# Values projected once per chunk, and the experts' layers issued two by two, in the second part of an attention and mixture-of-experts kernel

**Profile.** One profiled execution on the slowest core, in us unless ns is written; L12 is line 12 of the kernel. 1 busy time (PEld: TensorE's weight loads), 2 busy tenths in 40 slices (PEclk: granted clock), 3 DMA queues, 4 the chain that ended last, 5 costly groups with the idle time before them and its releaser, 6 DMA issues. The chain is left out here.

```text
span 1783.2 us, 51398 instructions
## 1 busy us (share of the span) xinstructions
PE 1668.0 (94%) x16594; PEld 1416.5 (79%) x16594; DVE 1462.1 (82%) x4986; ACT 1162.1 (65%) x3347; POOL 945.2 (53%) x1255
## 2 busy tenths in 40 slices
PE   5999999999999999999999964999999999999997
PEld 4788888888788887888888843888888888888896
DVE  5888888888888888888888845788888888888884
ACT  3878787787877878788787742455555455545552
POOL 2776776767766676676766731233333333333322
PEclk9999999999999999999999996999999999999998
DMA  5333333233332333323333210000000000000010
GB/s 184 76 76 83 79 80 80 74 83 76 80 80 73 83 78 80 78 74 83 77 78 80 72 39 24 2 19 19 20 20 19 20 19 20 19 20 19 20 25 13
DMA packets 104695, 100.00 MB, mean 56 GB/s; under 512 B 20705, under 2 KB 70754, under 8 KB 104290
## 3 DMA queue, kind: packets, MB, share of 16 engines
q1 hardware_dynamic: 103680, 96.79, 21.2%
q10 hardware_dynamic: 866, 1.26, 0.2%
HBM read 22.47 MB, written 8.39 MB: 17 GB/s over the span
## 5 line engine op out<-in xcount | busy, mean ns | idle before, releaser
L370 ACT ACTIVATE probs<-scores,neg_max 128x256 f32<-128x256 f32 (+1 forms) x1024 | 422.9, 437 | 72.3 <-DVE neg_max L488 69.5
L294 POOL TENSOR_TENSOR qk<-turned_ab,swapped_b 128x512 f32<-128x512 f32 x256 | 328.0, 1281 | 158.0 <-DMA swapped_b<-turned_ab 133.3
L477 DVE SCALAR_TENSOR_TENSOR turned_ab<-qk_p,bqk_sb,turn_sb 128x512 f32<-128x512 f32 x512 | 359.0, 743 | 58.4 <-PE qk_p L593 57.6
L488 DVE CUSTOM_DVE_ANT_0 scores<-scores,mask_sb 128x256 f32<-128x256 f32 (+1 forms) x1024 | 328.8, 394 | 66.5 <-PE scores L630 66.3
L357 ACT ACTIVATE probs_T<-turned_p 128x768 f32<-128x768 f32 x256 | 209.4, 818 | 94.5 <-PE turned_p L641 92.0
L593 PE MATMUL qk_p<-x_hl,w_hl 128*128 128x256 f32 x1536 | 252.3, 300 | 16.6 <-DVE turned_ab L477 9.8
L968 ACT ACTIVATE mid<-up 128x512 f32<-128x512 f32 x256 | 149.6, 607 | 168.3 <-PE up L1195 163.1
L1204 PEld LDWEIGHTS down<-w_sb,mid 128*128 128x128 f32 x2048 | 248.5, 193 | 11.9 <-ACT mid L968 1.7
L301 POOL TENSOR_TENSOR probs<-probs,inv 128x256 f32<-128x256 f32 x256 | 157.4, 615 | 178.5 <-DVE inv L496 176.3
L1204 PE MATMUL down<-w_sb,mid 128*128 128x128 f32 x2048 | 250.5, 276 | 1.3 <-DVE acc L1050 1.3
L593 PEld LDWEIGHTS qk_p<-x_hl,w_hl 128*128 128x128 f32 x1536 | 200.8, 192 | 52.0 <-issue 23.3
(11 more groups left out here) (114 smaller groups left out, 2722.6 us busy)
## 6 DMA issues: line engine op xcount, KB each, us to landing
swapped_b<-turned_ab SPq DMA_DIRECT2D x1024, 64.0 KB, 2.0
x_in<-in_x SPq DMA_DIRECT2D x32, 128.0 KB, 2.2
x_res<-in_x SPq DMA_DIRECT2D x32, 128.0 KB, 2.3
x<-x_new SPq DMA_DIRECT2D x32, 128.0 KB, 1.9
xb<-x SPq DMA_DIRECT2D x16, 256.0 KB, 3.1
xr<-x SPq DMA_DIRECT2D x16, 256.0 KB, 3.0
out<-fin SPq DMA_DIRECT2D x64, 64.0 KB, 1.8
w_sb<-in_w SPq DMA_DIRECT2D x2, 1024.0 KB, 8.2
```

Of the source, the lines that this page charges most:

```text
L294: pool.tensor_tensor(qk[row.parity][:, side, 2 * j:2 * j + 2, :], turned_ab[n % 4][:, 0, :, :], swapped_b[n % 4][:, :, :], ALU.add).then_i ...
L370: last = act.activation(probs[u % 4][:, h, at:at + keys], scores[u % 2][:, h, at:at + keys], ACT.Exp, scale=-1.0, bias=neg_max[u % 4][:, t ...
L477: last = dve.scalar_tensor_tensor(out=turned_ab[n % 4][:, :, c, :], in0=part, scalar=bqk_sb[:, col:col + 1], in1=turn_sb[:, side, :, :], o ...
L488: last = dve.tensor_tensor_reduce(s, s, mask_sb[:, COLS - keys:COLS], -1.0, 3.0e38, ALU.add, ALU.min, neg_max[u % 4][:, t, h:h + 1])
```

**Old kernel.**

- time, median of 3 runs: 1785.79 us (1785.11 to 1785.85)
- the profiled execution: 1784.98 us, its span 1783.2 us
- TensorE, matmuls: 1668.0 us busy, 94% of the span
- VectorE: 1462.1 us, 82%
- ScalarE: 1162.1 us, 65%
- GpSimd: 945.2 us, 53%
- mean granted clock of TensorE: 0.985

**Computes.**

```python
hn = layernorm(x, ln1_w, ln1_b)
q, k, v = jnp.split(hn @ in_proj_w.T + in_proj_b, 3, axis=-1)      # 16 heads of 8
scores = jnp.einsum('sbnd,tbnd->bnst', q, k) / np.sqrt(HEAD_DIM)   # causal over the 32 rows
attn = jnp.einsum('bnst,tbnd->sbnd', softmax(scores), v).reshape(s, b, h)
x1 = x + attn @ out_proj_w.T + out_proj_b
hn2 = layernorm(x1, ln2_w, ln2_b).reshape(s * b, h)
rp = jax.nn.softmax(hn2 @ router_w.T, axis=-1)                     # 8 experts, the best 2 kept
gates = jnp.sum(jax.nn.one_hot(topi, E) * topw[..., None], axis=1)
hmid = gelu(jnp.einsum('th,ehf->tef', hn2, w1))
y = jnp.einsum('tef,efh->th', hmid * gates[:, :, None], w2)
```

**Change tried.** It acts on `second_part`, its weights and the host's layout of them. The values of a chunk are projected by one matmul with 512 columns, with the features on the partitions, in an order of features that the host prepares. VectorE transposes them in blocks of 32, and ScalarE copies each of four blocks of partitions into its place in `v_x`, whose other places were set to zero once. The mask and its load go away.

TensorE issues the first layers of experts 0 and 1, 2 and 3, 4 and 5, 6 and 7 together, and after each pair the second layers of the pair before; those of experts 6 and 7 of a chunk come in the next step, behind the first layers of experts 0 and 1 of the chunk behind it. There are four `mid` buffers in place of two. VectorE's gates move with them. The scores go in two halves with the transposes `t2` between them, the exponential goes in two halves, VectorE's routing steps come earlier, and on ScalarE the last head of `k_x` comes ahead of the gelu of expert 7. The diff, cut to its core:

```diff
-        mid = [sb(f"mid{i}", [128, 2, TOK]) for i in range(2)]
+        mid = [sb(f"mid{i}", [128, 2, TOK]) for i in range(4)]
+        v_T = sb("v_T", [128, TOK])
-        USES = [(f"s{j}", 0, s_less, 4, j + 1) for j in range(4)]
-        USES += [("t2", -1, hn2_copied, 1, 1), ("logits", -1, route, 11, 2)]
-        USES += [(f"v{j}", 0, v_spread, 4, j + 1) for j in range(4)]
+        USES = [("s0", 0, s_less, 4, 1), ("s1", 0, s_less, 4, 2), ("t2", -1, hn2_copied, 1, 1),
+                ("s2", 0, s_less, 4, 3), ("s3", 0, s_less, 4, 4), ("logits", -1, route, 11, 2), ("v", 0, v_turned, 1, 1)]
...
 # GpSimd
+            pool.memset(v_x[:, :, :], 0.0)
...
 # ScalarE: gelu, place_values, step
-                        wait(act, down_ready, m.count(8, e - 1))
-                    act.activation(mid[e % 2][:, half, :], up[half][:, :], ACT.Gelu).then_inc(mid_ready, 1)
+                        wait(act, down_ready, m.count(8, e - 3))
+                    act.activation(mid[e % 4][:, half, :], up[half][:, :], ACT.Gelu).then_inc(mid_ready, 1)
+            def place_values(i, heads):
+                act.wait_ge(v_turned, i.count(1, 1))
+                wait(act, o_ready, i.count(1, 0))
+                for n in heads:
+                    of = slice(32 * n, 32 * n + 32)
+                    act.activation(v_x[of, :, :].rearrange("p c (g n f) -> p n (c g) f", g=4, n=4)[:, n, :, :],
+                                   v_T[of, :].rearrange("p (a f) -> p a f", f=HD2), ACT.Copy).then_inc(v_spread, 1)
...
                     if k == 0 and i.exists():
-                        act.wait_ge(s_less, i.count(4, 4))
                         wait(act, p_step, i.count(4, 0))
-                        act.activation(p_exp[:, :, :, :], s_sub[:, :, :, :], ACT.Exp, scale=HD2 ** -0.5).then_inc(p_ready, 1)
+                        for half in range(2):
+                            of = slice(half * CC // 2, (half + 1) * CC // 2)
+                            act.wait_ge(s_less, i.count(4, 2 * half + 2))
+                            act.activation(p_exp[:, of, :, :], s_sub[:, of, :, :], ACT.Exp, scale=HD2 ** -0.5).then_inc(p_ready, 1)
+                    if k == 7 and nxt.exists():
+                        spread(nxt, 1, (3,))
                     if m.exists():
                         gelu(m, k)
+                    if k == 4 and i.exists():
+                        place_values(i, range(4))
...
 # VectorE: step
                         if i.exists():
                             less_maxima(i)
-                        if t.exists():
-                            gate(t, 7)
                         if m.exists():
                             router_math(m, 0)
+                        if t.exists():
+                            gate(t, 6)
+                            gate(t, 7)
                     if k == 1 and i.exists():
 (p_sum)
+                    if k == 1 and m.exists():
+                        router_math(m, 1)
+                    if k == 1 and i.exists():
 (p_inv, p_exp)
-                    if k == 1 and m.exists():
-                        router_math(m, 1)
-                    if k >= 1 and m.exists():
-                        gate(m, k - 1)
+                    if k in (3, 5, 7) and m.exists():
+                        gate(m, k - 3)
+                        gate(m, k - 2)
                     if k == 3 and nxt.exists():
-                        normalise(xb[nxt.parity], mv1, root1[:, 1, :], y0[nxt.parity])
                         normalise(xb[nxt.parity], mv1, root1[:, 6, :], z1).then_inc(ln1, 1)
+                        normalise(xb[nxt.parity], mv1, root1[:, 1, :], y0[nxt.parity]).then_inc(ln1, 1)
-                    if k == 3 and i.exists():
-                        for j in range(4):
-                            dve.tensor_tensor(v_x[:, 4 * j:4 * j + 4, :], bank[BANK[f"v{j}"]][:, :].rearrange("p (c f) -> p c f", c=4),
-                                              vm_sb[:, :].unsqueeze(1).to_broadcast([128, 4, D]), ALU.mult).then_inc(v_spread, 1)
                     if k == 2 and i.exists():
+                        dve.wait_ge(v2_ready, i.count(1, 1))
+                        wait(dve, v_spread, i.count(4, 0))
+                        dve.transpose(v_T[:, :], bank[BANK["v"]][:, :]).then_inc(v_turned, 1)
 (p_T)
...
 # TensorE: step
-                            for j in range(4):
-                                (the scores of bank s{j})
+                            score(i, (0, 1))
                         if m.exists():
                             transposes("t2", z2, lambda: pe.wait_ge(ln2, m.count(4, 4)), t2_ready, m, i)
-                        if t.exists():
-                            second(t, 7)
+                        if i.exists():
+                            score(i, (2, 3))
 (logits)
-                    if m.exists():
+                    if k % 2 == 0 and m.exists():
                         first(m, k)
+                        first(m, k + 1)
+                    if k == 0 and t.exists():
+                        second(t, 6)
+                        second(t, 7)
                     if k == 0 and i.exists():
-                        for j in range(4):
-                            for n in range(4):
-                                tokens = ROWS * (4 * j + n)
-                                for g in range(4):
-                                    last = pe.matmul(bank[BANK[f"v{j}"]][32 * g:32 * g + 32, n * D:(n + 1) * D],
-                                                     hnT[:, tokens:tokens + ROWS], win_sb[:, 2 * D:3 * D],
-                                                     start=True, stop=True)
-                            last.then_inc(v2_ready, 1)
-                    if k >= 1 and m.exists():
+                        wait_bank(pe, "v", i)
+                        pe.matmul(bank[BANK["v"]][:, :], win_sb[:, 2 * D:3 * D], hnT[:, :], start=True, stop=True).then_inc(v2_ready, 1)
+                    if k in (2, 4, 6) and m.exists():
+                        second(m, k - 2)
                         second(m, k - 1)
                     if k == 5 and nxt.exists():
 (t1, o, q and k as before; r behind k == 6 as before)
```

More of the change, by code:

```diff
@@ L721, in __init__ @@
         self.hm_sb = sb("hm_sb", [128, 2, 4])
-        self.vm_sb = sb("vm_sb", [128, D])
         self.m32_f = sb("m32_f", [128, 16, ROWS])
@@ L730, in load @@
                          (self.bin_sb[:, :], n["b_in2"]), (self.ln_sb[:, :], n["ln_cols"]), (self.win_sb[:, :], n["w_in2"]),
-                         (self.vm_sb[:, :], n["value_mask"]), (self.bo2_sb[:, :], n["b_out2"]), (self.wo2_sb[:, :], n["w_out2"]),
+                         (self.bo2_sb[:, :], n["b_out2"]), (self.wo2_sb[:, :], n["w_out2"]),
                          (self.router_sb[:, :], n["router"]), (self.tri_sb[:, :, :], n["tri"]), (self.w1_sb[:, :, :], n["w1"]),
@@ L736, in wait_loaded @@
     def wait_loaded(self, engine):
-        engine.wait_ge(self.loaded, 16 * 13)
+        engine.wait_ge(self.loaded, 16 * 12)
 def second_part(nc, x1, out, weights):
@@ L754, in second_part @@
         router_sb, w1_sb, w2_sb, id_sb = weights.router_sb, weights.w1_sb, weights.w2_sb, weights.id_sb
-        hm_sb, vm_sb, m32_f, tri_sb = weights.hm_sb, weights.vm_sb, weights.m32_f, weights.tri_sb
+        hm_sb, m32_f, tri_sb = weights.hm_sb, weights.m32_f, weights.tri_sb
         w1_hl = sb("w1_hl", [D, 2, EXPERTS, FF], F32R)
@@ L823, in second_part @@
         v2_ready = sem("v2_ready")
+        v_turned = sem("v_turned")
         v_spread = sem("v_spread")
@@ L892, in step @@
                 if nxt.exists():
-                    wait(sp, ln1, (nxt + -2).count(3, 3))
+                    wait(sp, ln1, (nxt + -2).count(4, 4))
                     sp.dma_start(xb[nxt.parity][:, :, :], x1_chunks[nxt.number()]).then_inc(xb_loaded[nxt.parity], 16)
@@ L933, in step @@
                 if nxt.exists():
-                    pool.wait_ge(ln1, nxt.count(3, 2))
+                    pool.wait_ge(ln1, nxt.count(4, 2))
                     root(mv1[:, :, 1], root1, ln1_root, nxt, 7)
@@ L945, in step @@
                     pool.tensor_tensor(root1[:, 6, :], root1[:, 5, :], root1[:, 1, :], ALU.mult).then_inc(ln1_root, 1)
-                    pool.wait_ge(ln1, nxt.count(3, 3))
+                    pool.wait_ge(ln1, nxt.count(4, 4))
                     pool.tensor_tensor(y0[nxt.parity][:, :, :], y0[nxt.parity][:, :, :],
@@ L994, in step @@
                     if k == 0 and i.exists():
-                        act.wait_ge(s_less, i.count(4, 4))
                         wait(act, p_step, i.count(4, 0))
-                        act.activation(p_exp[:, :, :, :], s_sub[:, :, :, :], ACT.Exp, scale=HD2 ** -0.5).then_inc(p_ready, 1)
+                        for half in range(2):
[4 more added lines that the diff above has]
+                        spread(nxt, 1, (3,))
                     if m.exists():
                         gelu(m, k)
+                    if k == 4 and i.exists():
+                        place_values(i, range(4))
```

(79 more changed lines are left out.)

**Predicted.** TensorE set the pace before; afterwards a ring through three in-order engines would: 34 + 6.5 + 7, about 48 us a chunk against 42, 6 us times 16, about 100 us more. Predicted 1885 us, range 1835 to 1920.

**Outcome.** Slower: a run takes 7.7% more time than it did.

The changed kernel takes 1923.57 us (median of four runs, 1920.52 to 1928.44) against 1785.82 us: a ratio of 1.0774, 95% interval 1.0750 to 1.0797, slower by 138 us. Its profiled execution took 1922.61 us, with a span of 1920.5 us.

A forecast was written before the change was run, and what follows sets the result against it.

The forecast's parts named there:

- the ring: Second part: new orders chain three in-order engines in a cycle of waits, about 48 us a chunk, about 100 us more overall.
- TensorE sets the pace: Second part before the change: TensorE is busy 477.5 of 500 us, its gaps issue, not waits for other engines.
- up to 45 us if nothing else happens: Value matmuls on TensorE: 64 become one, 2.8 us less work a chunk, up to 45 us over 16 chunks.
- both links: VectorE's gates of experts 6 and 7 ahead of its softmax sums, about 6.5 us; output projection behind two second layers, some 7.
- 34 + 6.5 + 7 is about 48 us a chunk against 42: Second part, per chunk: VectorE's work plus two idle stretches against the old chunk time, 6 us more, times 16 chunks.
- the 7 us that VectorE was to idle for the output projection: VectorE idles some 7 us more a chunk because the attention's output projection stands behind two second layers on TensorE.
- 34: VectorE's own work a chunk after the change: from 36 us, without the 2.48 us masking, plus a short transpose.
- 6.5: VectorE's idle us before the gates of experts 6 and 7: exponential, table load, gelu, first layer, second layer and hand-overs.
- The 42: Second part before the change: a chunk takes about 42 us.
- The other side: If VectorE's idle stretches overlap work put in series, TensorE stays the limit, near 1757 us; chance of faster 0.07.

**Why the prediction was right in direction and too low in size.**

The forecast was 1885 us, with a range up to 1920; measured were 1923.6. The direction and the mechanism were right, the ring was too short.

**What bounds the kernel.** That TensorE sets the pace before the change was right: it is busy 478 of 500 us and waits for no engine. That the single value matmul saves up to 45 us if nothing else happens was right in kind: put into the old order alone, it made the kernel 37 us faster, with part of the saving turned into a new 1.6 us wait for a gelu.

**The main cause.** The new orders tie three in-order engines into one ring, which costs 141 us: with the experts issued one at a time again, and all else of the change kept, the kernel took 1782.5 us in place of 1923.6. Two links make up most of it. On VectorE the gates of experts 6 and 7 stand ahead of the softmax, so that 9 us of statistics, softmax and routing wait for a gelu, a first layer and a second layer; moving these two gates behind the softmax took back 51 us. On TensorE the attention's output projection stands behind two second layers; moving it ahead of them took back 26 us. Both moves together took back 113 us of the 141. The forecast named both links, and the wait of the paired first layers for one gelu. The other 28 us go with that wait, 48 of 500 us with both moves made, and with 5.7 us a chunk that VectorE still waits for the output projection; neither was taken away alone. That 141 us comes so near to the whole 138 is because the other parts nearly cancel: the new path of the values gains 37 us, and the smaller reorders that were kept with the experts one at a time cost 34.

**The sum.** The step that failed is "34 + 6.5 + 7 is about 48 us a chunk against 42": the ring was added up too short, above all in its last term, the 7 us that VectorE was to idle for the output projection. The steady step after the change is 51.2 us, of which VectorE was busy 33.8 (330.2 of 500 us), idle 6.9 ahead of the gates of experts 6 and 7, and idle 9.0 ahead of the output projection: 49.7. So 34 and 6.5 held, and 7, for which no working was given, was 2 us too small. The last 1.5 us are short waits and hand-overs that the sum left out. The 42 held: a steady step before the change is 42.0 us. So a steady chunk grew by 9.2 us and not by 6; as a mean over the whole second part, its first and last chunks included, the chunks lie 50.0 us apart in place of 41.1.

**Where the missing 2 us came from.** Most of them are the lower clock of TensorE. The forecast's prices were lengths in the kernel before, where TensorE did not wait for other engines. The ring makes it wait, and behind its longest waits it ran slower: after a wait of 3.5 us the second layers of experts 2 and 3, which lie on the ring ahead of the output projection, ran at a granted clock of 0.50 at first, and took 5.2 us in place of 3.7. With unused matmuls put into this wait, and into the 3.2 us in which TensorE waits for the second layernorm, the clock stayed at 1.00 there, those second layers took 3.8 us, and VectorE idled 7.6 us ahead of the output projection in place of 9.0: 1.4 of the 2 us. The other 0.6 us stay open. The kernel as a whole became only 10 us faster by it, since in seven of eight steps read the lower clock came behind another wait in its place, one of 2.4 to 3.1 us for a gelu; in the one step where it did not, the step took 49.1 us in place of 51.2. The Trainium skill, page "TensorE: Matmul & The Clock Gate", section "HAM oscillation — how this bites in real kernels", describes such a kernel, in which each wait, there for a DMA, sends the clock down and the next burst starts slow; the trace agrees, here for a wait for another engine, with 1.00 ahead of the wait and 0.50 behind it.

**What was not seen.** That routing now stands ahead of the scaling of the probabilities was not priced. With the pairing undone it makes VectorE wait 2.2 us a chunk for GpSimd's 5.4 us exponential, and the kernel is 34 us slower than with the new path of the values alone. That this wait is the cause of the 34 us is read from the trace; no run moved the routing alone. In the changed kernel that wait does not show, since VectorE idles for the second layer of expert 6 while GpSimd works.

**The other side.** The faster ending, in which VectorE's idle stretches overlap and TensorE stays the limit, did not come: TensorE's busy share fell to 80%.

**What to carry to other kernels.**

When a change regroups work on engines that each run in order, follow one item round all engines until it comes back to where it started, and add that ring up: the kernel goes at the pace of the ring, however little each engine is busy. Look above all at what stands behind each instruction that waits: two gates of 1.1 us each, set ahead of 9 us of work that did not need them, cost 51 us. And when a forecast says that TensorE will start to wait for long, price its matmuls behind those waits at the lower clock too, not at their old length alone: here they ran slow behind waits of 3.2 and 3.5 us (a mean granted clock of 0.59 and 0.50), and at 1.00 behind the wait of 2.2 us.

**What the runs showed of the hardware that was not expected.**

- Adding 22 matmuls of 512 columns to each chunk, whose results nothing uses, made the kernel 10 us faster (1913.1 against 1923.6 us). Behind the two waits that they filled the granted clock stayed at 1.00, in place of 0.50 and 0.59; but in seven of eight steps read it fell behind a third wait, to 0.54 in the step shown, and the second layers there took 4.0 to 5.1 us in place of 3.7.
- Moving two gates behind the softmax on VectorE took back 51 us, and moving the output projection ahead of two second layers on TensorE 26 us; together they took back 113 us: with one stretch of the ring shortened alone, a wait grew in another (TensorE's for a gelu from 2.2 to 3.1 us with the output projection moved).
